# A vision-transformer block: the way into the attention loop reordered, and part of the normalisation moved from VectorE to GpSimd

**Profile.** How to read it: one execution, slowest core, us unless ns; L and a number is a source line. 1 busy time by engine, 2 the same in 40 slices (tenths; PEclk the granted TensorE clock), 3 DMA queues, 4 the chain that set the end, 5 groups by cost and what they waited for, 6 DMA issues and landing times.

```text
span 339.3 us, 6305 instructions
## 1 busy us (share of the span) xinstructions
PE 315.6 (93%) x1928; PEld 268.2 (79%) x1928; DVE 207.4 (61%) x533; ACT 171.7 (51%) x394; POOL 144.2 (42%) x153
## 2 busy tenths in 40 slices
PE   5999999999799998997999988999999999999995
PEld 4887555568798888885788777998998899989873
DVE  0255559879768888889867728777622231112566
ACT  0201454796547777736545365443442456545183
POOL 2001647401625666465000237776775255532361
PEclk9999999999679999999999999999999999999999
DMA  8580611112411111007840445555454256653473
GB/s 251 166 331 15 239 36 58 55 56 94 138 46 49 46 48 46 33 2 297 289 161 26 129 147 175 169 159 132 165 155 139 79 185 202 189 186 95 156 214 97
DMA packets 19958, 44.56 MB, mean 131 GB/s; under 512 B 2292, under 2 KB 12210, under 8 KB 19676
## 3 DMA queue, kind: packets, MB, share of 16 engines
q1 hardware_dynamic: 16380, 36.36, 33.1%
q0 software_dynamic: 2400, 6.56, 6.2%
q10 hardware_dynamic: 1152, 1.32, 1.3%
HBM read 37.01 MB, written 7.22 MB: 130 GB/s over the span
## 4 chain that ended last, share of the span: by engine, by line
PE 75%; DVE 9%; ACT 4%; DMA 4%; issue 3%; POOL 3%; DVEq 0%; SPq 0%; ACTq 0%; POOLq 0%
PE banks L1616 12%; PE banks L1625 11%; PE banks L1534 8%; PE banks L1318 8%; PE banks L1363 6%; PE banks L1460 4%; PE banks L1436 4%; PE banks L1527 3%; PE banks L1368 3%; PE banks L1480 3%; PE banks L1408 3%; PE banks L1422 2%; DVE h_sb L1306 2%; PE banks L1603 2%; DMA qn_sb<-z_rows,gidx_sb 2%
## 5 line engine op out<-in xcount | busy, mean ns | idle before, releaser
L1616 PE MATMUL banks<-qn_sb,w_sb 128*128 128x128 f32 x400 | 49.1, 276 | 1.2 <-ACT qn_sb L687 1.0
L1616 PEld LDWEIGHTS banks<-qn_sb,w_sb 128*128 128x128 f32 x400 | 46.7, 192 | 1.9 <-ACT qn_sb L687 1.2
L1625 PE MATMUL banks<-w_sb,sq_sb 128*128 x200 | 47.1, 379 | 0.0
L687 ACT ACTIVATE qn_sb<-banks,col_sb 128x128 f32<-128x128 f32 x50 | 20.2, 455 | 46.8 <-PE banks L1603 46.0
L494 POOL DMA_INDIRECT qn_sb<-z_rows,gidx_sb x25 | 26.7, 1070 | 38.2 <-DVE gidx_sb L1141 22.9
L500 POOL DMA_INDIRECT y_rows<-pT_sb,sidx_sb x25 | 24.9, 995 | 42.2 <-DVE pT_sb L1239 41.6
L1239 DVE TENSOR_TENSOR pT_sb<-banks,p_sb 128x256 f32<-128x256 f32 x25 | 10.6, 424 | 48.8 <-PE banks L1625 45.7
L1625 PEld LDWEIGHTS banks<-w_sb,sq_sb 128*128 128x128 f32 x200 | 36.7, 190 | 4.3
L698 ACT ACTIVATE sq_sb<-banks,col_sb 128x128 f32<-128x128 f32 x100 | 31.2, 365 | 12.6 <-PE banks L1616 12.4
L1318 PE MATMUL banks<-patch_sb,wtok_sb 128*128 128x252 f32 (+1 forms) x120 | 26.5, 384 | 4.2 <-DMA wtok_sb<-in_w_tok 4.2
L1318 PEld LDWEIGHTS banks<-patch_sb,wtok_sb 128*128 128x128 f32 x120 | 23.0, 209 | 6.6 <-DMA wtok_sb<-in_w_tok 4.2
(11 more groups left out here) (243 smaller groups left out, 631.1 us busy)
## 6 DMA issues: line engine op xcount, KB each, us to landing
w_sb<-in_w SPq DMA_DIRECT2D x25, 512.0 KB, 3.9
w_sb<-in_w SPq DMA_DIRECT2D x1, 4096.0 KB, 12.3
vrep_sb<-v_rows SPq DMA_DIRECT2D x33, 114.0 KB
patch_sb<-in_patches SPq DMA_DIRECT2D x3, 756.0 KB, 4.5
qk_sb<-y_rows SPq DMA_DIRECT2D x10, 224.0 KB, 4.8
v_rows<-v_sb SPq DMA_DIRECT2D x11, 114.0 KB
z_rows<-h_sb SPq DMA_DIRECT2D x11, 114.0 KB
out_rows<-h_sb SPq DMA_DIRECT2D x10, 112.0 KB
```

The lines of the kernel that those rows point to most:

```text
L687: last = nc.scalar.activation(xsT_sb[:, (2 * s + c) * 128:(2 * s + c + 1) * 128], bank[1][:, c * 128:(c + 1) * 128], ACT.Identity, scale=c ...
L1616: last = nc.tensor.matmul(bank[2 + 2 * s + c // 2][:, (c % 2) * 128:(c % 2 + 1) * 128], w1_sb[:, w0:w0 + 128], xsT_sb[:, (2 * s + k) * 128 ...
L1625: last = nc.tensor.matmul(bank[6 + s][:, 0:D], hidT_sb[:, s * HID + k * 128:s * HID + (k + 1) * 128], w2_sb[:, ds(e * 4 * D + k * D, D)], ...
```

**Old kernel.**

| | us |
|---|---|
| three executions | 341.28, 341.83, 343.42 (median 341.83) |
| profiled execution, its own time | 342.04 |
| its span | 339.3 |
| busy: TensorE matmul / VectorE / ScalarE / GpSimd | 315.6 / 207.4 / 171.7 / 144.2 |

**Task.**

```python
q = _layernorm((x @ Wq.T).reshape(N, L, H, D).transpose(0, 2, 1, 3), gq, bq)
k = _layernorm((x @ Wk.T).reshape(N, L, H, D).transpose(0, 2, 1, 3), gk, bk)
v = (x @ Wv.T).reshape(N, L, H, D).transpose(0, 2, 1, 3)
scores = jnp.where(causal, jnp.einsum('nhld,nhmd->nhlm', q, k), NEG)
attn = jax.nn.softmax(scores, axis=-1)
out = jnp.einsum('nhlm,nhmd->nhld', attn, v).transpose(0, 2, 1, 3).reshape(N, L, EMB)
h = h + out @ Wo.T + bo
...
h = h + ffn(_layernorm(h))
```

**Modification.**

- TensorE, step 0: `turn_q(2)`, two filler matmuls, scores of tile 1, probabilities of tile 0, then `turn_k(2)`; before it was `turn_q(2)`, three fillers, `turn_k(2)`, scores, probabilities. ScalarE and VectorE follow the same order in step 0, and ScalarE's `keep_q(1)` comes ahead of the second square root.
- The second refinement (tiles 4 to 10) is done by GpSimd; VectorE keeps its reciprocal.
- The scaling of keys from tile 2 on (`norm_k`) is done by GpSimd.
- Elsewhere, one semaphore of the router (`top_set`) is replaced by the engine's own chain.

```diff
@@ -447,6 +447,12 @@
                 q, r = qk_sb[0:T, t * 2 * D:t * 2 * D + D], rs_sb[0:T, 2 * t * RW:(2 * t + 1) * RW]
                 scaled(pool, qn_sb[0:T, t % 2 * IPT * D:(t % 2 + 1) * IPT * D], q, r).then_inc(qn_set, 1)
 
+            def norm_k(t):
+                pool.wait_ge(kn_set, t)
+                pool.wait_ge(k_turned, t - 1)
+                k, r = qk_sb[0:T, t * 2 * D + D:(t + 1) * 2 * D], rs_sb[0:T, (2 * t + 1) * RW:(2 * t + 2) * RW]
+                scaled(pool, kn_sb[0:T, t % 2 * IPT * D:(t % 2 + 1) * IPT * D], k, r).then_inc(kn_set, 1)
+
             def spread(t):
                 pool.wait_ge(d_vrep[t % RING], 48 * (t // RING + 1))
                 if t >= 2:
@@ -467,10 +473,28 @@
                 link(pool.tensor_tensor(att, tmp[:, :, 0, :], tmp[:, :, 1, :], ALU.add))
                 pool.tensor_tensor(att, att, tmp[:, :, 2, :], ALU.add).then_inc(att_set, 1)
 
+            def refine():
+                a, b = EARLY * 2 * NH, NT * 2 * NH
+                v, r, u = ss_sb[0:T, a:b], newton_sb[0:T, a:b], newton_sb[0:T, NT * 2 * NH + a:NT * 2 * NH + b]
+                pool.wait_ge(inverse_set, 1)
+                link(pool.tensor_tensor(u, r, r, ALU.mult))
+                link(pool.tensor_tensor(u, u, v, ALU.mult))
+                link(pool.tensor_scalar(u, u, -0.5, 1.5, ALU.mult, ALU.add))
+                rs = rs_sb[0:T, IPT * a:IPT * b].rearrange("p (n i c) -> p n i c", i=IPT, c=2)
+                r, u = [x.rearrange("p (n c) -> p n c", c=2).unsqueeze(2).broadcast_to([T, (b - a) // 2, IPT, 2]) for x in (r, u)]
+                pool.tensor_tensor(rs, r, u, ALU.mult).then_inc(rs_set, 1)
+                pool.wait_ge(rs_set, 2)
+
             norm(0)
             norm(1)
             spread(0)
             norm(2)
+            norm_k(2)
+            norm(3)
+            spread(1)
+            norm_k(3)
+            refine()
+
             def powers(n, a, b):
                 pq = rr_sb[0:T, 0:2 * NT].rearrange("p (k t) -> p k t", k=2)[:, :, a:b]
                 pool.wait_ge(pq_set, n)
@@ -481,9 +505,10 @@
                     powers(1, 0, CUT[0])
                 if t >= 1:
                     gather_images(t - 1)
-                if t + 3 < NT:
+                if 1 <= t < NT - 3:
                     norm(t + 3)
-                if t + 1 < NT:
+                    norm_k(t + 3)
+                if 1 <= t < NT - 1:
                     spread(t + 1)
             gather_images(NT - 1)
             powers(2, CUT[0], CUT[1])
@@ -614,10 +639,15 @@
                 nc.scalar.activation(attT_sb[:, :], bank[2][:, 0:2 * T], ACT.Copy).then_inc(attT_kept, 1)
 
             def attn_step(t, s):
-                if ahead(t, 2):
-                    keep_q(t + 2, s)
-                    keep_k(t + 2, s)
-                keep_pT(t)
+                if isinstance(t, int) and t == 0:
+                    keep_q(2, 0)
+                    keep_pT(0)
+                    keep_k(2, 0)
+                else:
+                    if ahead(t, 2):
+                        keep_q(t + 2, s)
+                        keep_k(t + 2, s)
+                    keep_pT(t)
                 if ahead(t, 1):
                     exp_half(t + 1, 1 - s, 0)
                     exp_half(t + 1, 1 - s, 1)
@@ -631,9 +661,9 @@
                     keep_q(0, 0)
                 if t == 9:
                     keep_k(0, 0)
+            keep_q(1, 1)
             root(1)
             nc.scalar.activation(al_sb[:, 78:79], con_sb[:, K_ZERO:K_ZERO + 1], ACT.Exp)
-            keep_q(1, 1)
             exp_half(0, 0, 0)
             exp_half(0, 0, 1)
             keep_k(1, 1)
@@ -877,12 +907,12 @@
                 dve.wait_ge(ss_set_cr, (EARLY if n == 0 else NT) + 2)
                 nc.vector.tensor_scalar(ss_sb[0:T, a:b], ss_sb[0:T, a:b], 1.0 / HD, EPS, ALU.mult, ALU.add).then_inc(var_set, 1)
 
-            def newton(n, part):
-                a, b = (0, EARLY * 2 * NH) if n == 0 else (EARLY * 2 * NH, NT * 2 * NH)
+            def newton(part):
+                a, b = 0, EARLY * 2 * NH
                 v, r = ss_sb[0:T, a:b], newton_sb[0:T, a:b]
                 u = newton_sb[0:T, NT * 2 * NH + a:NT * 2 * NH + b]
                 if part == 0:
-                    dve.wait_ge(root_set, n + 1)
+                    dve.wait_ge(root_set, 1)
                     link(nc.vector.reciprocal(r, r))
                     link(nc.vector.tensor_tensor(u, r, r, ALU.mult))
                     return
@@ -891,7 +921,7 @@
                 rs = rs_sb[0:T, IPT * a:IPT * b].rearrange("p (n i c) -> p n i c", i=IPT, c=2)
                 r, u = [x.rearrange("p (n c) -> p n c", c=2).unsqueeze(2).broadcast_to([T, (b - a) // 2, IPT, 2]) for x in (r, u)]
                 nc.vector.tensor_tensor(rs, r, u, ALU.mult).then_inc(rs_set, 1)
-                dve.wait_ge(rs_set, n + 1)
+                dve.wait_ge(rs_set, 1)
 
             def column_sums(n):
                 if n == 0:
@@ -927,7 +957,7 @@
             for t in range(EARLY, NT):
                 qkv_step(t, t % 2)
                 if t in (4, 5):
-                    newton(0, t - 4)
+                    newton(t - 4)
                 elif t in (6, 7):
                     norm_k(t - 6, t - 6)
                     column_sums(t - 6)
@@ -980,20 +1010,20 @@
                 stats(h1_sb, t)
 
             def attn_step(t, s):
-                if ahead(t, 2):
-                    keep_k(t + 2, s)
-                if ahead(t, 1):
-                    shift(t + 1, 1 - s)
+                if isinstance(t, int) and t == 0:
+                    shift(1, 1)
+                    keep_k(2, 0)
+                else:
+                    if ahead(t, 2):
+                        keep_k(t + 2, s)
+                    if ahead(t, 1):
+                        shift(t + 1, 1 - s)
                 if behind(t, 2):
                     finish(t - 2)
-                if ahead(t, 3):
-                    norm_k(t + 3, 1 - s)
                 if isinstance(t, int) and t == NT - 1:
                     norm_z(0)
                     norm_z(1)
                 select(t, s)
-                if isinstance(t, int) and t == 0:
-                    newton(1, 1)
                 if isinstance(t, int) and t == 8:
                     aggregate(mv2_sb, 0, CUT[0], NT, h1_stats)
                     variances(0, CUT[0])
@@ -1030,9 +1060,10 @@
             dve.wait_ge(n_max, 1)
             link(nc.vector.tensor_reduce(nrm_sb[:, 7:8], bank[7][:, 256:384], AX.X, ALU.max))
             shift(0, 0)
-            norm_k(2, 0)
             keep_k(1, 1)
-            newton(1, 0)
+            dve.wait_ge(root_set, 2)
+            late = newton_sb[0:T, EARLY * 2 * NH:NT * 2 * NH]
+            nc.vector.reciprocal(late, late).then_inc(inverse_set, 1)
             attn_tiles(dve, attn_step)
 
 
@@ -1486,14 +1516,19 @@
                     nc.tensor.matmul(bank[6][:, :], ident, con_sb[:, K_ID:K_ID + 512], start=True, stop=True)
 
             def attn_step(t, s):
-                if ahead(t, 2):
-                    turn_q(t + 2, s)
-                    if isinstance(t, int) and t == 0:
-                        busy(3)
-                    turn_k(t + 2, s)
-                if ahead(t, 1):
-                    scores(t + 1, 1 - s)
-                turn_probs(t, s)
+                if isinstance(t, int) and t == 0:
+                    turn_q(2, 0)
+                    busy(2)
+                    scores(1, 1)
+                    turn_probs(0, 0)
+                    turn_k(2, 0)
+                else:
+                    if ahead(t, 2):
+                        turn_q(t + 2, s)
+                        turn_k(t + 2, s)
+                    if ahead(t, 1):
+                        scores(t + 1, 1 - s)
+                    turn_probs(t, s)
                 if behind(t, 2):
                     output(t - 2, ahead(t, 2))
                 values(t, s)
```

More of the change, by code:

```diff
@@ L216, in vit_kernel @@
         z_turned, zT_set_cr, pre_made, pre_kept_cr = sem("z_turned"), sem("zT_set_cr"), sem("pre_made"), sem("pre_kept_cr")
-        top_set, idx_set, abel_set = sem("top_set"), sem("idx_set"), sem("abel_set")
+        idx_set, abel_set = sem("idx_set"), sem("abel_set")
         onehot_set, ranked, experts_set = sem("onehot_set"), sem("ranked"), sem("experts_set")
@@ L230, in vit_kernel @@
         diff_set = sem("diff_set")
-        count_set = sem("count_set")
+        count_set, inverse_set = sem("count_set"), sem("inverse_set")
         poly_set, stats_done = sem("poly_set"), sem("stats_done")
@@ L1048, in top @@
                 dve.wait_ge(pre_kept_cr, t + 3)
-                nc.vector.max(top_sb[0:T, t * 8:(t + 1) * 8], v_sb[0:T, t * PW + D:(t + 1) * PW]).then_inc(top_set, 1)
-                dve.wait_ge(top_set, t + 1)
+                link(nc.vector.max(top_sb[0:T, t * 8:(t + 1) * 8], v_sb[0:T, t * PW + D:(t + 1) * PW]))
                 nc.vector.max_index(idx_sb[0:T, t * 8:(t + 1) * 8], top_sb[0:T, t * 8:(t + 1) * 8],
```

**After the run.** The edit saved 1.1% of the run time.

| | before | after |
|---|---|---|
| median, 16 executions each (us) | 341.50 | 338.44 |
| lowest to highest (us) | 338.19 to 343.42 | 335.12 to 339.95 |
| profiled execution (us), its span (us) | 342.04, 339.3 | 335.12, 332.5 |

The ratio is 0.9892, with a 95% interval from 0.9867 to 0.9918: 1.1% faster. (It is worked out over all the executions; the quotient of the two medians is 0.9910.) The profiled execution of after is the fastest of its sixteen, so its span (6.8 us shorter) shows more than the medians (3.1 us). That difference between one trace and the median is the question of this study.

What follows compares the result with a forecast made beforehand. The prediction took TensorE and ScalarE to bound the loop at 7.6 us per tile, with gains only on the way in: 1.9 + 1.2 + 3.4 = 6.5 us, discounted to 5.8, giving 336.0 us, from 334.0 to 339.6.

Steps and rivals of the forecast that it cites:

- The order brings 1.9 us, the refinement 1.2 us more, and they add: Way into the loop: tile 0's values start about 1.9 us sooner; the refinement off VectorE returns some 1.2 us.
- The scaling of keys on GpSimd brings nothing in the steady part: Steady attention loop, 7.6 us per tile: VectorE's key product stands in no wait, so moving it should bring nothing.
- The fall of the clock behind the gap goes away: 3.4 us: Behind the gap before tile 1's values: granted clock 0.50, an 11.0 us step instead of 7.6; removing this gives 3.4 us.
- the discount: On the whole sum: 6.5 us cut to 5.8 us, since the clock's drop may come back in part.
- If the gap shrinks under 1 us, that drop goes too: TensorE's 1.92 us gap before tile 1's values: under 1 us, the clock drop behind it disappears, worth 3.4 us.
- strongest counter-case: Way in: clock still falls, or GpSimd delivers tile 4's factors late; about 339.5 us (within 1%: 0.22).

**Why the prediction was right, and what in it was wrong.**

The forecast was 336.0 us with a range from 334.0 to 339.6 us, and faster by over 1%; measured were 338.44 us, and 1.1% faster. Direction and range held, at the low end of the gain: 3.1 us instead of the 5.8 us forecast.

**The main cause of the gain.** The second refinement of the inverse deviations and the scaling of the next keys left VectorE, where they stood in front of its part in keeping tile 3's keys, for which ScalarE and, behind it, TensorE waited. Alone, with the old order, moving them to GpSimd gave 338.08 us (ratio 0.9881, from 0.9836 to 0.9927), the median of the whole change. The new order alone gave 342.18 us (ratio 1.0007, from 0.9977 to 1.0037). Together, in the traces, they bring tile 4's query transposes 3.5 us forward: at 18.83 us behind a common mark instead of 22.37 us. Some 0.6 us of this is already clock: with only the idle time of the kernel before filled, they came at 21.74 us, so that the path itself is 2.9 us shorter. The GpSimd part alone has only 0.8 us of these 2.9 us. That its median is that of the whole is in part luck with the clock, which fell less in its six executions than in those of the whole change (five of six against 12 of 28 with a mean clock of 0.994 or above).

**"The order brings 1.9 us, the refinement 1.2 us more, and they add."** The sum of 3.1 us was near (2.9 us), the split was wrong. The order brought tile 0's values forward by 1.7 us even alone (2.1 us in the whole change), but tile 1's by 0.26 us, because ScalarE then waited 2.20 us instead of 0.79 us for VectorE. The GpSimd part alone brought tile 4's queries forward by 1.4 us (0.6 us of it clock), the order on top of it by another 2.1 us. The order is worth something only once VectorE is out of the way.

**What the sum left out: the loop's end.** Of the 2.9 us, 0.6 us are lost again there. From the loop's last values to the first router product the kernel before with its idle time filled takes 5.82 us, the changed kernel between 6.46 and 6.85 us in four profiles. In each of them GpSimd waits there for a transfer of values (0.58 to 1.22 us) and TensorE for GpSimd (0.71 to 1.06 us); in the profiles of the kernels whose loop reaches this point 0.9 us later or more, GpSimd doesn't wait for the transfer. That leaves about 2.25 us, which fits the 2.0 to 2.7 us between executions of a like mean clock.

**"The scaling of keys on GpSimd brings nothing in the steady part."** Right: five tiles take 37.88 us in both kernels, while VectorE's work falls from 33.24 to 29.23 us. With the scaling from tile 4 on put back on VectorE, the time was 335.93 us beside 337.47 us for the unedited kernel, no loss. What the prediction left out is the way in: for tile 3 the scaling does lie on the path, since with the order alone TensorE waited 0.61 us for it. With the refinement back on VectorE, but the keys on GpSimd, tile 1's values start at 17.72 us; with both on VectorE at 19.49 us. The wait of 0.61 us lies in that difference; how much of the rest is due to the keys was not worked out.

**"The fall of the clock behind the gap goes away: 3.4 us."** This is the step that was mis-sized. In the profiled execution it came whole: before, the granted clock was 0.50 from 90 to 95 us and one step took 11.0 us; after, the clock was 1.00 and every step 7.58 us. The median does not keep it. In 48 executions of the kernel before none had a mean clock of 0.997 or above and 40 had 0.986 or below; of 28 of the changed kernel 9 had 0.997 or above (median 335.25 us) and 10 lay from 0.983 to 0.986 (339.48 us). One of the latter, profiled, had its falls at 150 to 157 us, where the loop ends, and at 185 to 188 us, before the experts. From the loop's last values to the first expert product it lost 4.0 us. The fall before the experts is no price of the change, since kernels with the old way in have it too. The one at the loop's end stands in no profile of a kernel with the old way in: it came right behind the longer wait there, and with that end shortened by moving a table (below) none of 12 executions had a mean clock under 0.995, where 16 of the 28 had 0.990 or less. So the clock was saved at one place and, as far as the mean clocks tell, lost at another in about half of the executions. At a like mean clock the change is worth 2.0 to 2.7 us, and over all these executions the medians are 341.81 and 338.16 us apart by 3.65 us; so by this estimate the clock gave about 1 to 1.6 us net, where 3.4 us were counted, or 2.7 us after the discount. The fall on the way in was itself priced fairly: it costs 4.0 us in the trace (tile 5's queries at 33.36 us, with the gap filled at 29.32 us), and filling the gap alone took 2.7 us off the median.

**"If the gap shrinks under 1 us, that drop goes too."** The gap shrank to 1.19 us, not under 1 us. Of seven profiles with a gap of 1.14 to 1.20 us there and the fillers ahead of it in place, six kept the clock behind it and one lost it. So the condition was wrong, and that the fall stayed away all the same is in part luck.

**Does idle time bring the fall?** Two experiments say that it can. With two filler matmuls in the gap of 1.92 us of the kernel before, the fall on the way in was gone and the time went from 342.01 to 339.29 us. With the changed kernel's own fillers taken out of step 0, the clock fell right there and tile 4's queries came 3.15 us later, but the time of 338.88 us is not separated from the 337.47 to 338.44 us of the unedited kernel. And it is no rule of one gap: one execution kept its clock behind a gap of 2.08 us, another lost it behind 1.19 us. What decides between executions of one kernel was not found.

**What the strongest counter-case got right.** It said that the clock still falls somewhere, with 339.5 us. That is the time of the ten executions with mean clock 0.983 to 0.986, 339.48 us; it only looked for the fall on the way in, and in the one of them that was profiled it came at the loop's end and before the experts. GpSimd was not late with tile 4's factors: its four operations of the refinement took 3.0 us in sum, and the scaling of tile 4's queries waited for the gathers, not for them.

**What to carry to other kernels.**

Where several waits end within a few tenths of a microsecond on the way into a loop, take the shared engine out of the way first and reorder second; the order alone can be worth nothing. When a stage runs ahead by some microseconds, look at its end for what now comes too late: here it was a transfer. A gain from the clock that one trace shows is a gain of that execution: weigh it by how many executions show the same mean clock, and look for the next idle stretch of TensorE where it can fall instead. The end of a loop deserves the same look as its start: moving one 2.5 us ScalarE operation from behind this loop into ScalarE's idle time gave 335.57 us (ratio 0.9829 to the kernel before, from 0.9791 to 0.9868), where the change itself stands at 0.9892. Of the 1.86 us that it saved at the loop's end, 0.9 us were lost again before the routing was inverted; what it gained beyond the rest goes with a clock that fell less.

**What the runs showed of the hardware.**

The clock's fall moves. In the fourteen profiles of variants of one program TensorE's clock fell to the lower of its two levels on the way into the loop in four, at the loop's end in one, and before the experts in nine; four of the fourteen kept 1.00 at all three. One of the nine fell also at 321 to 325 us, near the end. A fall before the experts stretches the time from the routing's inversion to the first expert product from 11.0 to between 12.3 and 12.7 us, with the same instructions.

VectorE's product of two SBUF tensors and GpSimd's products hold each other up. In the kernel before, the same instruction, `kn_sb` of 114x768, takes 0.95 us at 79.47 us, where GpSimd is idle (from 67.04 to 82.27 us), and 1.98 us at 57.28 us, where GpSimd works on a product. GpSimd's next product, 1.49 us elsewhere, then takes 2.21 us:

```profile
54.71 0.95 DVE L296 TENSOR_TENSOR kn_sb<-qk_sb,wtok_sb 114x768 f32<-114x768 f32 x1
54.76 2.25 POOL L296 TENSOR_TENSOR qn_sb<-qk_sb,wtok_sb 114x768 f32<-114x768 f32 x1
...
56.97 1.47 POOL L456 TENSOR_TENSOR vd_sb<-vrep_sb,con_sb 114x768 f32<-114x768 f32 x1
...
57.28 1.98 DVE L296 TENSOR_TENSOR kn_sb<-qk_sb,wtok_sb 114x768 f32<-114x768 f32 x1
...
58.40 2.21 POOL L296 TENSOR_TENSOR qn_sb<-qk_sb,wtok_sb 114x768 f32<-114x768 f32 x1
...
79.47 0.95 DVE L296 TENSOR_TENSOR kn_sb<-qk_sb,wtok_sb 114x768 f32<-114x768 f32 x1
```

The times read as taking turns rather than as both running slower: GpSimd's product at 56.97 us keeps its 1.47 us and ends at 58.44 us, VectorE's ends 0.82 us behind that, and GpSimd's next is longer by 0.72 us. At 54.71 us VectorE was first, by 0.05 us: its product kept its 0.95 us, and GpSimd's took 2.25 us. With the keys back on VectorE one instance took 1.80 us in the same way, from 83.27 to 85.07 us, beside a GpSimd product from 82.78 to 84.25 us. The Trainium skill names the two as rivals on the page GPSIMD Engine Reference, section Key points: GpSimd shares its SBUF interfaces with VectorE, and contends with instructions of VectorE that have two SBUF inputs. By that rule, the trace agrees, 0.95 against 1.98 us. In the steady loop, where most of VectorE's operations read PSUM, the 7.2 us of work that GpSimd gained in five tiles slowed none of them enough to move the period of 7.58 us.
